# Mask, slope and maximum of the first attention written by one bf16 matmul; exact scores on 64 rows

## The chip, the cores and the metric

One core of one Trainium2 chip runs the whole program. The time is the device time of one execution in microseconds; lower is better. TensorE (PE) does matmuls into PSUM (eight banks of 512 f32 columns), VectorE (DVE), ScalarE (ACT) and GpSimd (POOL) do the rest, SyncE issues transfers. All engines run their own instruction streams and meet at semaphores.

## What is computed

For each of 32 images of 256 x 256: a Haar transform over three levels whose bands are weighed by learned factors, then a two-layer network on 257 tokens (a class token and the 256 rows) of 256 features. The part that the change touches is the first attention:

```
q = rmsnorm(x @ wq.T) * q_norm_w      # 16 heads of 64
k = rmsnorm(x @ wk.T) * k_norm_w      # 4 heads of 64, each used by 4 query heads
v = x @ wv.T
scores = q k^T / 8 + slope[h] * (key - query)
masked where key > query or key < query - 128      # -inf
y = softmax(scores) @ v ;  h = h + y @ wo.T
```

Behind it follow a feed-forward layer with FP8 rounding, a second attention of 16 heads of 16 with rotary positions, and a mixture of experts, whose routed part uses global token order and runs once at the end.

## The kernel before

One image is one pass through six parts: `token` (Haar and its weights), `first` (layer norm, q/k/v projections of the first attention, and its row maxima), `att0` (exact scores, softmax, context, output projection), `middle` (feed-forward, then projections and row maxima of the second attention), `att1` (the second attention itself) and `last`. Each part is a generator on every engine with a fixed number of steps (`STRETCHES`), and `weave` writes the parts of different images into one stream by those steps: `att0(i)` goes with `middle(i-1)`, `last(i-2)` and `token(i+1)`, then `att1(i-1)` goes with `first(i+1)`. The order on each engine is therefore fixed at build time; only semaphores hold it up. Tokens are handled in three tiles of 86, 86 and 85; a query tile sees a window of keys (`KR0`, 471 columns for a head in all), a key tile a window of queries (`QR0`, 470 columns).

The softmax is shifted by a rough row maximum, computed ahead from bf16 q and k:

- In `first`, DVE scales k and q by the norms (L1482). A key head serves an even and an odd query head, which sit in rows 0 to 63 and 64 to 127 of the q tile; so k is stored in 8 tiles of `qk`, each with one half of its rows zero, and every score matmul runs over all 128 rows. ACT copies k (L1196) and q (L1200) to bf16 in `qkb`.
- TensorE computes a rough head in three bf16 matmuls into one of the banks 5, 6, 7. DVE adds the slope and mask table `biasq` and takes the row maximum with three `tensor_tensor_reduce` (L1491), each followed by a read of its accumulator. Three transposes (L783) turn the maxima, and ACT writes their negative to `shift0` (L1204).
- In `att0`, `score(h)` puts the exact transposed scores of a head into bank 0 or 1: three f32 matmuls, each with a bf16 matmul behind it that adds the negative maximum (`identb` times `shift0`). DVE adds slope times distance and mask from `relm` and writes SBUF (L1505, `pre`); ACT takes the exponential of that (L1213, `pr0`). `score(h)` waits for the bias of head h-2. Context (`t_vx`) and sums (`t_sumsel`) are matmuls on column tiles of the array. The reciprocal of the sums (L1523) is spread to the rows by eight f32 matmuls of `sumback`, with two banks in turn; DVE multiplies y0 by each (L1510), and `wo0` projects.

An f32 matmul is two instructions (two passes) in the profile. L677 is the line of the helper through which nearly all matmuls go, so the tiles tell them apart. In the end the second expert weight (`ew2`) is loaded over `biasq`.

Of the kernel before, what the change touches and what calls it, by code (L numbers as in the profile page):

```python
# [24 lines left out]
ALU = mybir.AluOpType  # L25
# [8 lines left out]
P = 128  # L34
# [20 lines left out]
W2 = 471  # L55
MASKED = -1e30
# [119 lines left out]
def build_tower(nc, a, out):  # L176
    with ExitStack() as ctx:
# [51 lines left out]
        relm = table("relm", [TT, W0])  # L229
        biasf = sb("biasq", [P, H * W2], BF16)  # L230
        biasq = biasf[:, :].rearrange("p (h n) -> p h n", h=H)
# [24 lines left out]
        relq = rec[0:TT, 0:W2]  # L256
        loads.append((relq, a["relq"]))
# [16 lines left out]
        qk = sb("qk", [P, 16, TP])  # L274
# [89 lines left out]
        rsum_wide = signal("rsum_wide", 8)  # L364
        y0_ready = signal("y0_ready", 8)
# [53 lines left out]
        def inside(host, at, shape):  # L419
# [33 lines left out]
        ew2 = biasf[:, :].bitcast(F32)[:, 0:NE * 256]\  # L453
            .rearrange("p (g n) -> p g n", g=NE)
# [31 lines left out]
        SETUP_DVE = 48  # L486
# [15 lines left out]
        def _(sp):  # L502
# [9 lines left out]
            sp.dma_start(ew2, a["ew2"]).then_inc(experts_loaded, 16)  # L512
# [162 lines left out]
        def _(pe):  # L675
# [46 lines left out]
            def first(i):  # L722
# [46 lines left out]
                for h in range(H):  # L769
                    if h % 8 == 0:  # L770
                        pe.wait_ge(qk0_bf16.sem, qk0_bf16.at(i, 3 + h // 8))
                    j, g = h // 2, h // 4
                    if h >= 3:
                        pe.wait_ge(rowmax0.sem, rowmax0.at(i, h - 2))
                    for (t0, tn), (k0, kn), kc in zip(TILES, KR0, KC0):
                        m = mm(PS[0:tn, 5 + h % 3, kc:kc + kn], qkb[:, j, t0:t0 + tn],
                               qkb[:, 8 + 4 * (h % 2) + g, k0:k0 + kn])
                    m.then_inc(rough0.sem, 1)
                    if h % 2:
                        yield  # L780
# [1157 lines left out]
```

## Time and profile before

| | |
|---|---|
| median of 3 runs | 5972.07 us (5956.99 to 6020.44) |
| profiled execution, own time | 5972.07 us |
| its span | 5970.3 us |
| mean granted clock of TensorE | 0.883 |
| PE, DVE, ACT, POOL busy | 86%, 56%, 28%, 13% of the span |

A granted clock of 1.00 is 2.4 GHz and 0.50 is 1.2 GHz; a value between them in a stretch is a mixture in time. The images in their steady state follow each other within 163.8 to 177.1 us. Busy time of PE is that of its matmul records, which are modelled at their ends, so differences of start times are read where a matmul's price matters.

### The profile page before, as it was taken

To read this page: it belongs to the slowest core of one execution; us is meant where nothing else is said; L and a number is where in the kernel's file an instruction comes from. 1 tells how busy PE (TensorE), PEld (TensorE's weight loads), DVE (VectorE), ACT (ScalarE), POOL (GpSimd) and SP (SyncE) were. 2 spreads that over 40 slices of the span, in tenths; PEclk is the share of its full clock that TensorE was granted. 3 is DMA by queue.
4 is the path that set the end of the run, shared out by engine and by line. 5 is a ranking of instruction groups with operands and counts; after the bars stand their busy time and mean duration, and the time that the engine had idled before them with its cause. 6 is when DMAs were issued, how large, how long until landed. Compare 5 with 4: busy or idle time off the path is not lost.

```text
span 5970.3 us, 93344 instructions
## 1 busy us (share of the span) xinstructions
PE 5147.1 (86%) x35108; PEld 3757.7 (63%) x35108; DVE 3328.1 (56%) x11156; ACT 1647.5 (28%) x3617; POOL 768.5 (13%) x1764
## 2 busy tenths in 40 slices
PE   4788898998988898889898889999888898988477
PEld 3566666666666666666666666666666666665355
DVE  4555555566556555566555555665555556555433
ACT  1232233222322333222322232233223322231100
POOL 1201111111111111111011111110111111100000
PEclk9798899989888999998988999898889989887677
DMA  1000000000000000000000000000000000000000
GB/s 54 4 3 4 3 5 5 5 5 5 3 5 3 5 5 5 5 5 5 3 5 3 5 5 5 5 5 3 5 3 4 5 5 3 3 1 4 24 0 0
DMA packets 18932, 33.10 MB, mean 6 GB/s; under 512 B 3102, under 2 KB 12560, under 8 KB 17856
## 3 DMA queue, kind: packets, MB, share of 16 engines
q1 hardware_dynamic: 10048, 18.85, 1.0%
q10 hardware_dynamic: 8448, 8.42, 0.5%
q8 instruction: 275, 4.51, 0.3%
q14 instruction: 161, 1.32, 0.1%
HBM read 18.78 MB, written 8.50 MB: 5 GB/s over the span
## 4 chain that ended last, share of the span: by engine, by line
PE 63%; DVE 27%; ACT 4%; issue 4%; DMA 0%; SPq 0%; POOL 0%; DVEq 0%; POOLq 0%; ACTq 0%
PE PS L677 63%; DVE t_mtok L1612 4%; DVE t_qkb L1597 2%; DVE t_qk L1482 2%; DVE PS L1491 2%; ACT t_h L1173 1%; DVE t_y L1510 1%; ACT t_qkb L1196 1%; DVE t_smalla L1414 1%; DVE t_qr L1587 1%; DVE t_mtok L1491 1%; DVE t_att L1505 1%; DVE t_qr L1585 1%; DVE t_sq L1583 1%; DVE t_smalla L1415 1%
## 5 line engine op out<-in xcount | busy, mean ns | idle before, releaser
L677 PE MATMUL PS<-t_shift,t_identb 128*128 128x256 bf16 (+4 forms) x2592 | 675.2, 263 | 0.0
L677 PE MATMUL PS<-t_qr,t_km 128*128 128x256 f32 x2048 | 655.6, 417 | 0.0
L677 PE MATMUL PS<-t_qk 128*86 128x214 f32 (+2 forms) x3072 | 647.0, 321 | 0.4 <-DVE t_att L1505 0.4
L677 PE MATMUL PS<-t_qkb 128*128 128x256 bf16 (+3 forms) x2560 | 397.1, 281 | 147.2 <-ACT t_qkb L1200 77.3
L1491 DVE CUSTOM_DVE_ANT_0 PS<-PS,t_biasq 86x86 f32<-86x86 f32 (+2 forms) x1536 | 435.2, 352 | 106.6 <-PE PS L677 106.3
L1213 ACT ACTIVATE t_att<-t_att 86x470 f32<-86x470 f32 x512 | 303.5, 593 | 646.5 <-DVE t_att L1505 615.3
L677 PEld LDWEIGHTS PS<-t_qk 128*86 128x86 f32 x3072 | 421.6, 169 | 93.1 <-issue 23.1
L677 PEld LDWEIGHTS PS<-t_qkb 128*86 128x86 bf16 (+2 forms) x2560 | 216.9, 127 | 349.7 <-ACT t_qkb L1200 89.1
L1639 DVE TENSOR_SCALAR t_km<-t_qr,t_headmask 128x256 f32<-128x256 f32 x512 | 205.2, 429 | 407.8 <-PE PS L677 406.8
L1505 DVE SCALAR_TENSOR_TENSOR t_att<-t_relm,PS 86x470 f32<-86x470 f32 x512 | 326.9, 639 | 179.9 <-PE PS L677 104.2
L677 PEld LDWEIGHTS PS<-t_qr,t_km 128*128 128x128 f32 x2048 | 358.4, 208 | 103.0 <-issue 31.2
L1278 ACT ACTIVATE t_att<-PS 128x512 f32<-128x512 f32 x512 | 304.7, 595 | 291.2 <-PE PS L677 290.4
L1612 DVE TENSOR_REDUCE t_mtok<-PS 128x2 f32<-128x512 f32 x512 | 345.9, 680 | 2.2 <-PE PS L677 2.1
L677 PEld LDWEIGHTS PS<-t_shift,t_identb 128*86 128x86 bf16 (+2 forms) x2592 | 307.9, 119 | 57.6 <-ACT t_shift L1204 0.8
L609 POOL TENSOR_TENSOR t_sq<-t_sq 128x258 f32<-128x258 f32 x256 | 173.2, 677 | 1287.3 <-ACT t_sq L1186 1286.6
L677 PE MATMUL PS<-t_att,t_vx 86*64 86x214 f32 (+2 forms) x3072 | 287.3, 326 | 1.1 <-ACT t_att L1213 1.1
L677 PE MATMUL PS<-t_y,t_wo 128*128 128x257 f32 x1024 | 288.0, 404 | 0.0
L667 POOL PARTITION_ALL_REDUCE t_u<-t_xnb x32 | 63.4, 1981 | 1678.3 <-DVE t_xnb L1432 1678.3
L677 PE MATMUL PS<-t_xna,t_wq 128*128 128x257 f32 x1024 | 273.8, 404 | 1.6 <-DVE t_xna L1432 1.6
L1482 DVE SCALAR_TENSOR_TENSOR t_qk<-t_qk,t_qkw,PS 128x257 f32<-128x257 f32 (+1 forms) x512 | 226.7, 480 | 71.8 <-PE PS L677 63.5
L677 PEld LDWEIGHTS PS<-t_att,t_vx 86*64 86x64 f32 x3072 | 211.0, 147 | 80.6 <-issue 42.2
L677 PEld LDWEIGHTS PS<-t_xna,t_wq 128*128 128x128 f32 x1024 | 192.2, 202 | 53.7 <-issue 14.1
(305 smaller groups left out, 9274.7 us busy)
## 6 DMA issues: line engine op xcount, KB each, us to landing
t_img<-in_x SPq DMA_DIRECT2D x32, 256.0 KB, 2.6
out_tokens<-t_osb ACTq DMA_DIRECT2D x32, 172.0 KB
out_tokens<-t_osb ACTq DMA_DIRECT2D x32, 85.0 KB
t_wq<-in_wq SPq DMA_DIRECT2D x1, 1024.0 KB
t_wo<-in_wo SPq DMA_DIRECT2D x1, 1024.0 KB
t_wq<-in_ew SPq DMA_DIRECT2D x1, 1024.0 KB, 5.0
t_wo<-in_ew SPq DMA_DIRECT2D x1, 1024.0 KB, 7.6
t_biasq<-in_ew SPq DMA_DIRECT2D x1, 1024.0 KB, 10.8
```

Source lines behind the costliest of these rows:

```text
L609: add = G.tensor_tensor(into, into, sq[:, n, :], op=ALU.add)
L667: pool.partition_all_reduce(amax, n1.xn[:, :, :], P, ABSMAX).then_inc(absmax_done.sem, 1)
L677: return pe.matmul(o, l, r, start=start, stop=stop, skip_group_check=loose)
L1173: cp = A(dst, src, ACT.Copy)
L1213: A(pr0[:, h % 6, :], pre[:, h % 2, :], ACT.Exp).then_inc(probs0.sem, 1)
L1278: A(pr1[:, h % 8, :, :], PS[:, h % 2, :].rearrange("p (t n) -> p t n", t=2), ACT.Exp)\
L1482: V.scalar_tensor_tensor(qk[r, m, 0:T], qk[r, m, 0:T], qkw0[r, n:n + 1], PS[r, 4 + n // 8, 0:T], ALU.mult, ALU.mult)\
L1491: m = V.tensor_tensor_reduce(out=o, in0=o, in1=biasq[0:tn, h, kc:kc + kn], scale=1.0, scalar=-3e38, op0=ALU.add, op1=ALU.max, accum_out=mt ...
L1505: V.scalar_tensor_tensor(pre[:, h % 2, :], relm[:, :], SLOPES[h], PS[0:TT, h % 2, 0:W0], ALU.mult, ALU.add).then_inc(biased0.sem, 1)
L1597: V.tensor_scalar(kmb[:, h % 4, :], qr[:, 2 + h // 8, 0:256], headmask[:, h // 8, h:h + 1], None, ALU.mult).then_inc(kmb_ready.sem, 1)
L1612: V.tensor_reduce(mtok1[:, :, h:h + 1], PS[:, 4 + h % 2, :].rearrange("p (t n) -> p t n", t=2), axis=AX_X, op=ALU.max).then_inc(rowmax1.se ...
L1639: V.tensor_scalar(km[:, h % 4, :], qr[:, 2 + c, 0:256], headmask[:, c, h:h + 1], None, ALU.mult).then_inc(km_ready.sem, 1)
```

## The change

- Three bf16 tables replace `relm`, `biasq` and `shift0`. `maskw` (112 rows, 16 heads, 86 columns) holds for each head an identity in rows 0 to 85, three bf16 pieces of the slope, three of the slope times the row, and 16 rows of which one is ones (row 96+h for head h). `maskk` (92 rows, 471 columns) and `maskq` (112 rows, 470 columns) hold the mask, the distance and constants; ACT writes the negative maxima into rows 96 to 111 of `maskq`, in three pieces that follow the query windows. One bf16 matmul of a head's `maskw` with `maskk` or `maskq` then writes mask and slope (and, with `maskq`, the negative maximum) for the whole bank.
- k is stored in 4 tiles, with the same head in both halves of the rows. An exact head is the mask matmul and three f32 matmuls on its own 64 rows. ACT takes the exponential from PSUM; the DVE step and `pre` go. `score(h)` waits for the exponential of head h-2.
- Rough heads go in pairs: two mask matmuls into two banks (4 and 5, or 6 and 7), then six matmuls that alternate between the two halves of the rows. DVE takes three plain maxima over both banks.
- `sumback` goes in pairs on 64 rows each, and DVE multiplies two tiles of y0 at once; the projection is reordered to suit.
- `ew2` is loaded in two halves over `wp1` and `sumback`.

```diff
-        relm = table("relm", [TT, W0])
-        biasf = sb("biasq", [P, H * W2], BF16)
+        maskw = sb("maskw", [MK, H, TT], BF16)
+        maskq = sb("maskq", [MK, W0], BF16)
+        maskk = sb("maskk", [MR, W2], BF16)
...
-        qk = sb("qk", [P, 16, TP])
+        qk = sb("qk", [P, 12, TP])
...
@@ TensorE, first(i)
-                for h in range(H):
-                    if h % 8 == 0:
-                        pe.wait_ge(qk0_bf16.sem, qk0_bf16.at(i, 3 + h // 8))
-                    j, g = h // 2, h // 4
-                    if h >= 3:
-                        pe.wait_ge(rowmax0.sem, rowmax0.at(i, h - 2))
-                    for (t0, tn), (k0, kn), kc in zip(TILES, KR0, KC0):
-                        m = mm(PS[0:tn, 5 + h % 3, kc:kc + kn], qkb[:, j, t0:t0 + tn],
-                               qkb[:, 8 + 4 * (h % 2) + g, k0:k0 + kn])
-                    m.then_inc(rough0.sem, 1)
+                for j in range(8):
+                    if j % 4 == 0:
+                        pe.wait_ge(qk0_bf16.sem, qk0_bf16.at(i, 2 + j // 4))
+                    if j == 1:
+                        pe.wait_ge(qk0_ready.sem, qk0_ready.at(i, 12))
+                    if j >= 2:
+                        pe.wait_ge(rowmax0.sem, rowmax0.at(i, j - 1))
+                    b = 6 - 2 * (j % 2)
+                    for s in range(2):
+                        mm(PS[0:TT, b + s, 0:W2], maskw[0:MR, 2 * j + s, :], maskk[:, :], True, False, loose=True)
+                    for t, ((t0, tn), (k0, kn), kc) in enumerate(zip(TILES, KR0, KC0)):
+                        for s in range(2):
+                            r = slice(64 * s, 64 * s + 64)
+                            m = mm(PS[0:tn, b + s, kc:kc + kn], qkb[r, j, t0:t0 + tn], qkb[r, 8 + j // 2, k0:k0 + kn],
+                                   False, t == 2, loose=True)
+                    m.then_inc(rough0.sem, 1)
@@ TensorE, att0(i)
                 def score(h):
-                    j, g = h // 2, h // 4
+                    j, b = h // 2, h % 2
+                    r = slice(64 * b, 64 * b + 64)
                     if h >= 2:
-                        pe.wait_ge(biased0.sem, biased0.at(i, h - 1))
+                        pe.wait_ge(probs0.sem, probs0.at(i, h - 1))
+                    elif h == 0:
+                        pe.wait_ge(shift0_ready.sem, shift0_ready.at(i, 3))
+                    mm(PS[0:TT, b, 0:W0], maskw[:, h, :], maskq[:, :], True, False, loose=True)
                     for t in range(3):
                         (q0, qn), c0 = QR0[t], QC0[t]
-                        o = PS[0:TT, h % 2, c0:c0 + qn]
-                        mm(o, qk[:, 8 + 4 * (h % 2) + g, t * TT:(t + 1) * TT], qk[:, j, q0:q0 + qn], True, False)
-                        if h == 0 and t == 0:
-                            pe.wait_ge(shift0_ready.sem, shift0_ready.at(i, 1))
-                        m = mm(o, identb[:, h:h + 1].broadcast_to([P, TT]), shift0[:, q0:q0 + qn], False, True)
+                        m = mm(PS[0:TT, b, c0:c0 + qn], qk[r, 8 + j // 2, t * TT:(t + 1) * TT],
+                               qk[r, j, q0:q0 + qn], False, t == 2, loose=True)
                     m.then_inc(scores0.sem, 1)
...
+                for n in range(4):
+                    if n:
+                        pe.wait_ge(y0_ready.sem, y0_ready.at(i, n))
+                    for s in range(2):
+                        r = slice(64 * s, 64 * s + 64)
+                        m = mm(PS[:, s, 0:T], sumback[r, 2 * n + s, :], rsum[r, :])
+                    m.then_inc(rsum_wide.sem, 1)
...
@@ ScalarE
-                for r0, n in ((0, 8), (64, 12)):
-                    A(qkb[r0:r0 + 64, n:n + 4, :], qk[r0:r0 + 64, n:n + 4, 0:T], ACT.Copy).then_inc(qk0_bf16.sem, 1)
+                A(qkb[:, 8:12, :], qk[:, 8:12, 0:T], ACT.Copy).then_inc(qk0_bf16.sem, 1)
...
-                A(shift0[0:H, :], PS[0:H, 4, 0:T], ACT.Copy, scale=-1.0).then_inc(shift0_ready.sem, 1)
+                for (q0, qn), c0 in zip(QR0, QC0):
+                    A(maskq[96:MK, c0:c0 + qn], PS[0:H, 4, q0:q0 + qn], ACT.Copy, scale=-1.0)\
+                        .then_inc(shift0_ready.sem, 1)
...
-                    A(pr0[:, h % 6, :], pre[:, h % 2, :], ACT.Exp).then_inc(probs0.sem, 1)
+                    A(pr0[:, h % 6, :], PS[0:TT, h % 2, 0:W0], ACT.Exp).then_inc(probs0.sem, 1)
@@ VectorE
-                        m = V.tensor_tensor_reduce(out=o, in0=o, in1=biasq[0:tn, h, kc:kc + kn], scale=1.0,
-                                                   scalar=-3e38, op0=ALU.add, op1=ALU.max,
-                                                   accum_out=mtok[0:tn, t, h:h + 1])
+                        m = V.tensor_reduce(mtok[:, t, 2 * j:2 * j + 2], PS[0:TT, b:b + 2, kc:kc + kn], axis=AX_X,
+                                            op=ALU.max)
...
-                    V.scalar_tensor_tensor(pre[:, h % 2, :], relm[:, :], SLOPES[h], PS[0:TT, h % 2, 0:W0],
-                                           ALU.mult, ALU.add).then_inc(biased0.sem, 1)
```

## Rows read from the trace of the kernel before

**Rows 1.** page, busy time of each engine, and the engines' shares of the chain that ended last

```profile
PE 5147.1 (86%) x35108; PEld 3757.7 (63%) x35108; DVE 3328.1 (56%) x11156; ACT 1647.5 (28%) x3617; POOL 768.5 (13%) x1764
...
PE 63%; DVE 27%; ACT 4%; issue 4%; DMA 0%; SPq 0%; POOL 0%; DVEq 0%; POOLq 0%; ACTq 0%
```

**Rows 2.** stretches of one image each (start:end, length, then busy us of each engine)

```profile
2237.80:2401.70 163.90, 146.18 (x1068) 107.28 (x1068) 98.07 (x340) 50.44 (x112) 24.16 (x55) 0.95 0.02 4
...
3256.80:3430.80 174.00, 156.50 (x1067) 114.51 (x1067) 98.39 (x340) 50.45 (x112) 24.10 (x55) 0.87 0.02 4
```

**Rows 3.** timeline of PE, two exact heads running and what follows (start, us)

```profile
2912.04 0.53 PE L677 MATMUL PS<-t_qk 128*86 128x214 f32 x2
...
2913.05 0.56 PE L677 MATMUL PS<-t_qk 128*86 128x214 f32 x2
...
2914.10 1.10 PE L677 MATMUL PS<-t_h,t_ones 128*128 128x257 f32 x4
2915.04 0.52 PE L677 MATMUL PS<-t_qk 128*86 128x214 f32 x2
```

**Rows 4.** timeline of PE, tiled matmuls between others

```profile
2974.93 0.20 PE L677 MATMUL PS<-t_shift,t_identb 128*86 128x85 bf16 x1
2975.06 0.70 PE L677 MATMUL PS<-t_root,t_expand 32*128 32x257 f32 x2
2975.69 1.02 PE L677 MATMUL PS<-t_att,t_vx 86*64 86x214 f32 x12
2976.64 0.70 PE L677 MATMUL PS<-t_root,t_expand 32*128 32x257 f32 x2
2977.27 1.35 PE L677 MATMUL PS<-t_u,t_rotate 128*128 128x257 f32 x4
```

**Rows 5.** timeline of PE, the rough heads and the end of the second attention

```profile
2888.33 0.82 PE L677 MATMUL PS<-t_qkb 128*86 128x86 bf16 x9 [1.69 <-ACT t_qkb L1200]
...
2892.39 0.41 PE L677 MATMUL PS<-t_qkb 128*86 128x86 bf16 x3 [0.43 <-DVE t_mtok L1491]
...
2899.60 1.13 PE L677 MATMUL PS<-t_rsum,t_spread 16*128 16x257 f32 x4 [1.31 <-DVE t_rsum L1652]
...
2901.55 2.08 PE L677 MATMUL PS<-t_y,t_wp 128*128 128x257 f32 x4 [0.28 <-DVE t_y L1632]
```

**Rows 6.** groups by line and form on DVE and ACT

```profile
L1612 DVE TENSOR_REDUCE t_mtok<-PS 128x2 f32<-128x512 f32 x512 | 345.9, 680 | 2.2 <-PE PS L677 2.1
L1505 DVE SCALAR_TENSOR_TENSOR t_att<-t_relm,PS 86x470 f32<-86x470 f32 x512 | 326.9, 639 | 179.9 <-PE PS L677 104.2 <-issue 45.2 <-DVE t_dots L1442 25.3
...
L1482 DVE SCALAR_TENSOR_TENSOR t_qk<-t_qk,t_qkw,PS 64x257 f32<-64x257 f32 x256 | 123.5, 482 | 70.7 <-PE PS L677 63.5
...
L1414 DVE SCALAR_TENSOR_TENSOR t_smalla<-t_smalla 86x3 f32<-86x3 f32 x192 | 58.0, 302 | 6.6
...
L1414 DVE SCALAR_TENSOR_TENSOR t_smallb<-t_smallb 86x3 f32<-86x3 f32 x192 | 30.6, 159 | 6.6
...
L1196 ACT ACTIVATE t_qkb<-t_qk 64x1028 bf16<-64x1028 f32 x64 | 67.8, 1059 | 221.5 <-DVE t_qk L1482 220.8
```

**Rows 7.** whom PE waited for over the span (us in total, times, longest)

```profile
PE PS L677 <- ACT t_qkb L1200: 77.3, 29, 7.4
...
PE PS L677 <- DVE t_mtok L1491: 45.1, 98, 1.0
```

**Rows 8.** stretches of 24 us ahead of the rough maximum's copy, best and worst

```profile
2213.80:2237.80 24.00, 18.64 (x156) 11.11 (x148) 21.11 (x112) 6.41 (x9) 0.00 (x0) 0.97 0.01 1
...
4430.20:4454.20 24.00, 21.73 (x104) 12.26 (x103) 13.55 (x79) 0.98 (x2) 0.00 (x0) 0.57 0.00 0
```

**Rows 9.** timeline of DVE, first piece of two rough heads running

```profile
2889.69 0.28 DVE L1491 CUSTOM_DVE_ANT_0 PS<-PS,t_biasq 86x86 f32<-86x86 f32 x1
...
2890.53 0.28 DVE L1491 CUSTOM_DVE_ANT_0 PS<-PS,t_biasq 86x86 f32<-86x86 f32 x1
```

**Rows 10.** timeline of all engines at the start

```profile
31.37 7.43 DVE L1359 TENSOR_SCALAR t_biasq<-t_rec 86x471 bf16<-86x471 f32 x16 [21.40 <-DMA t_rec<-in_relq]
```

More of the change, by code:

```diff
@@ L55 @@
 W2 = 471
+MR, MK = 92, 112
 MASKED = -1e30
@@ L1356, in _ @@
             w8i, w8m, w8f, w8g = w8x[0].bitcast(I32), w8x[1].bitcast(I32), w8x[2], w8x[3]
-            for h in range(H):
-                setup(V.tensor_scalar(biasq[0:TT, h, :], relq, SLOPES[h], None, ALU.mult))
+            for t, src in stage:
+                setup(V.tensor_copy(t, src))
             setup(V.tensor_copy(identb[:, :], ident[:, 0:H]))
@@ L1524, in att0 @@
                 yield
-                for j in range(8):
-                    scale(j)
+                for n in range(4):
+                    scale(n)
+                    yield
                     yield
@@ L1846, in tables, with pieces @@
     t["cosT"], t["sinT"] = np.cos(ang).astype(np.float32), np.sin(ang).astype(np.float32)
-    relm = np.full((TT, W0), MASKED, np.float32)
-    for n, ((q0, qn), c0) in enumerate(zip(QR0, QC0)):
-        key, q = n * TT + np.arange(TT)[:, None], q0 + np.arange(qn)[None, :]
-        ok = (key <= q) & (key >= q - WINDOW) & (key < T)
-        relm[:, c0:c0 + qn] = np.where(ok, (key - q).astype(np.float32), MASKED)
-    t["relm"] = relm
-    relq = np.full((TT, W2), MASKED, np.float32)
-    for n, ((k0, kn), c0) in enumerate(zip(KR0, KC0)):
-        q, key = n * TT + np.arange(TT)[:, None], k0 + np.arange(kn)[None, :]
-        ok = (key <= q) & (key >= q - WINDOW)
-        relq[:, c0:c0 + kn] = np.where(ok, (key - q).astype(np.float32), MASKED)
-    t["relq"] = relq
+    def pieces(x):
+        out = []
+        for _ in range(3):
+            x = np.asarray(x, np.float64)
+            bits = x.astype(np.float32).view(np.uint32).astype(np.uint64)
+            top = ((bits + 0x7FFF + ((bits >> 16) & 1)) & 0xFFFF0000).astype(np.uint32).view(np.float32)
+            out.append(top)
+            x = x - top
+        return np.stack(out)
+    slope, row = np.array(SLOPES, np.float64), np.arange(TT)
+    maskw = np.zeros((MK, H, TT), np.float32)
+    maskw[row, :, row] = 1.0
+    maskw[TT:TT + 3] = pieces(slope)[:, :, None]
+    maskw[TT + 3:MR] = pieces(slope[:, None] * row)
+    maskw[96 + hd, hd, :] = 1.0
+    t["maskw"] = maskw.reshape(MK, H * TT)
+    maskq = np.zeros((MK, W0), np.float32)
+    maskk = np.zeros((MR, W2), np.float32)
+    for m, at, sign, spans, starts in ((maskq, QC0, -1.0, QR0, "q"), (maskk, KC0, 1.0, KR0, "k")):
+        for n, ((c0, cn), k0) in enumerate(zip(spans, at)):
+            mine, other = n * TT + row[:, None], c0 + np.arange(cn)[None, :]
+            key, q = (mine, other) if starts == "q" else (other, mine)
+            ok = (key <= q) & (key >= q - WINDOW) & (key < T)
+            m[0:TT, k0:k0 + cn] = np.where(ok | (q >= T), 0.0, MASKED)
+            m[TT:TT + 3, k0:k0 + cn] = sign * (other - n * TT)
+            m[TT + 3:MR, k0:k0 + cn] = -sign
+    t["maskq"], t["maskk"] = maskq, maskk
     p, col = np.arange(TT)[:, None], np.arange(NCOL)[None, :]
```

122 lines of the change are left out of this document (51 added, 71 removed).

## The prediction

> **What bounds the kernel now.** I read the page first. TensorE is busy 86% of the span and holds 63% of the chain that ended last; VectorE is busy 56% and holds 27%; ScalarE 4% [rows 1]. So two resources share the end: TensorE nearly everywhere, VectorE in places. I then cut the span into images, from one copy of the negative maximum (L1204) to the next. Two of these show what an image costs: 163.9 us at a granted clock of 0.95, and 174.0 us at 0.87, with the same number of matmuls [rows 2]. In slow time, counted at 1.2 of 2.4 GHz, that is 163.9 x 0.10 = 16 us against 174.0 x 0.26 = 45 us. The 10.1 us between them are 0.35 us for each microsecond at the low level. The clock therefore belongs in this forecast as much as any instruction.
>
> Then the timeline of TensorE, stage by stage. In `att0` it goes through the exact heads without ever waiting for one of them; it waits there for the normalisations of `middle` and `last`, woven into the same steps. At the end of `first`, while the rough maxima run beside the end of `att1`, VectorE is the slower one: a rough head takes it 0.84 us (2890.53 - 2889.69) [rows 9], and TensorE, which needs about 0.2 us a head (471 bf16 columns at 2.4 GHz), waits for it and for ScalarE's bf16 copies (0.43 and 1.69 us) [rows 5].
>
> **The change, part by part**, per image, at the high clock.
>
> (a) Exact heads on TensorE. Before, a head is 470 f32 columns in two passes at two cycles a column (0.783 us) and 470 bf16 ones (0.196): 0.98. Two in a row start 1.01 us apart [rows 3]. After the second, which ends on a bf16 matmul of 85 columns, the four passes of 257 columns behind it take 0.94 instead of 4 x 0.214 = 0.86: 0.08 us of their weight load shows [rows 3]. So a head costs some 1.10. After the change the columns are the same, but one matmul uses 112 rows and the others 64. That 64 of 128 rows is another shape of the array is seen at the nearest rows, the f32 matmuls on 32 rows: two passes of 257 columns (0.43 us) and the next matmul starts 0.63 us later, 0.20 over; the way in, behind a bf16 matmul of 85 columns (0.04), takes 0.13, or 0.09 over; twelve matmuls on halves of the columns take 0.95 where 0.78 would do if the two halves ran side by side throughout [rows 4]. I take 0.10 in and 0.20 out: 1.28 a head, 0.18 more than now, 16 x 0.18 = 2.9 us. Bounds: nothing for either turn (0.98 a head, -1.9 us), or 0.30 in and 0.20 out (1.48, +6.1). About 0.6 of it falls into waits that TensorE has anyway. Taken: +2.3.
>
> The Trainium skill, "TensorEngine Tiling (Array Packing)", section Key Properties, says that changing the tiling mode drains the engine, while changing tiles within a mode does not. The rows on 32 rows agree with a turn that costs; no row here has 64 rows. By the page the sum is the one taken; without turns it would be that of rival 3.
>
> (b) The bias leaves VectorE: 16 x 0.64 us [rows 6]. Nearly all of it lay beside TensorE's work. It shows where a bias fell inside a chain that TensorE waits for: the small step of the second normalisation's root (L1414) averages 302 ns in work set a and 159 in b, six of them an image, so 6 x 0.143 = 0.86 us [rows 6]; one more bias, 0.64, stands ahead of the rotations of `middle`. Taken: -1.5 (bounds 0 and -3).
>
> (c) The exponential now reads PSUM, and `score(h)` waits for the exponential of h-2 instead of its bias. Behind that wait stand all later matmuls of TensorE. The exponential of an odd head is one step ahead of the score that needs it, behind a copy of y0; copy and exponential take 1.0 us, less than the head that TensorE computes meanwhile. Taken: 0, up to +1.5.
>
> (d) The turned maximum is copied in three pieces instead of one before the first head may start: +0.2 (0 to 0.5).
>
> (e) `sumback` on 64 rows, two at a time: eight matmuls of 0.43 before, four pairs of about 0.73 with the turns, -0.5 on TensorE; VectorE's eight products become four of twice the size. That stretch is shared by both engines, so -0.3 (0 to -0.6).
>
> (f) The start of the rough part. Sixteen scalings of q and k (L1482, 0.48 each) become twelve, and of two ScalarE copies of k (1.06 each [rows 6]) one stays. The chain k scaled, k copied, first q copied shortens by about 2 us; TensorE's wait for it, 77.3 us over the run [rows 7], or 2.4 an image, is then nearly gone: -2.0 (0 to -2.4).
>
> (g) A pair of rough heads on TensorE: two masks of 471 bf16 columns (0.39), a turn in and out (0.3), six matmuls on alternating halves of the rows, 0.2 if they run side by side and 0.4 if not; I take 0.4, since six weight loads stand among them. 1.09 against 0.43 now, 8 x 0.66 = +5.3 (bounds 0.59 and 1.3 a pair: +1.3 and +7.0). VectorE needs less: three reductions of 172, 344 and 426 elements. The nearest row, 512 elements from PSUM in 0.68 us [rows 6], gives some 1.2 us for the three, started back to back, against 1.68 for two heads [rows 9]. It stops being the bound: its waits of 45.1 us over the run [rows 7], 1.4 an image, go, the last transposes come 0.6 sooner, and 0.5 of the 1.31 us in which TensorE waits for the reciprocal (L1652) is filled, 0.3 behind a VectorE product likewise [rows 5]; and with gaps that follow from these, 3.8 in all. Net of (f) and (g): +5.3 - 3.8 - 2.0 = -0.5. The work moves from VectorE into TensorE's idle time, and hardly shortens the stretch by itself.
>
> (h) Setup: 7.4 us of table work on VectorE [rows 10] become three copies of about 2.4, against 0.7 MB more to load: -3 once.
>
> Sum without the clock: +2.3 - 1.5 + 0 + 0.2 - 0.3 - 0.5 = +0.2 an image, x 31 = +6, and -3: 5975 against this execution's own 5972.1 (its span 5970.3 and 1.8 around it), which is also the median of the three runs.
>
> (i) The clock. Ahead of each L1204 I took the 24 us that hold the rough part, for nine images: granted 0.57 to 0.97, mean 0.75 [rows 8], so 12 us at the low level in each, though TensorE had run at the high level until it began to wait there. In the image shown it waited 1.69, 0.43 and 1.31 us [rows 5] and then worked at the low level through the projection (four passes from 2901.55, 2.08 us where the four of [rows 3] take 1.10). The change fills just these waits with matmuls. I expect half of the low time there to go: 6 us x 0.35 = -2.1 an image, -66 in all. Bounds: none and all of it (-4.2). The Trainium skill, "TensorE: Matmul & The Clock Gate", section The HAM clock gate, has the same direction: the low clock is the default and activity releases it. This trace agrees in that the level falls after waits.
>
> Forecast: 5975 - 66 = about 5905 us, 1.1% less.
>
> **The rivals.** (1) The clock is as low as before in the rough part, or falls elsewhere by as much: TensorE stands still at more places in `att0` once its heads have turns between them. Then the sum without it, 5975. For it: the low spells behind the normalisations in `att0` are untouched. Against: the filled waits. (2) Slower: the turns of shape cost more. The change adds 27 turns in the exact heads (16 from mask to scores, 11 back, as five heads are followed by a tiled matmul anyway), 8 for sumback and 16 in the rough part: 51 an image, priced at 0.17 on average. Each 0.04 more costs 2 us an image, 63 in all; at 0.21 the forecast's gain is gone, and at 0.27 the time is 5905 + 160 = 6065. For it: the way in behind a long matmul has no row here, and it then exposes a weight load that was hidden. Against: 0.20 is the largest excess among the rows [rows 4]. (3) The turns on 64 rows cost next to nothing and the halves run side by side: 16 x 0.3 less in (a), 8 x 0.3 less in (g), partly idle then: -6 an image, 5905 - 185 = 5720. Against: the rows on 32 rows; for it: other shapes may behave otherwise. (4) The change doesn't pair the rough halves at all: they write different banks and are issued alternately, so they can, but if not, that is the 0.4 already taken.
>
> **How the numbers follow.** Chances: forecast 0.40, rival 1 0.20, rival 2 0.25, rival 3 0.15. About 1% is what a measurement of this kernel can tell from no change; the three runs spread by that much (5957 to 6020). Faster by over 1% (below 5912): half and a bit of the forecast case, 0.22, rival 3 with 0.15, and a few of the rest: 0.42. Slower by over 1% (above 6032): most of rival 2, and rival 1 where the clock falls further in `att0`: 0.28. Within: 0.30. The range leaves out the far half of rival 3 and the far end of rival 2: 5760 to 6075.
>
> **What would show each step.** In the profile after: (a) exact heads 1.28 us apart when back to back, with TensorE's idle time in front of the f32 matmul; (b) no 302 in the first L1414 group; (c) a new line in which PE waits for the exponential, below 1 us an image; (f) PE's wait for the bf16 copies near zero; (g) rough pairs 1.1 us on TensorE and 1.2 on VectorE; (i) the 24 us windows at a mean near 0.87. The forecast is wrong if a turn costs far from 0.17 us, or if the clock moves by more than the turns do: 0.01 of granted clock over an image is 3.4 us at the low level, or 1.2 us.

## The result, and the profile after

| | before | after |
|---|---|---|
| median, 4 runs each | 5985.9 us (5956.99 to 6020.44) | 6355.76 us (6353.58 to 6362.98) |
| ratio, 95% interval | | 1.0617 [1.0555, 1.068] |
| profiled span | 5970.3 us | 6355.1 us |
| granted clock of TensorE | 0.883 | 0.818 |

The change made the kernel 6% slower; 5905 was forecast and 6075 was the end of the range. First the page: busy time by engine, then the engines' shares of the chain that ended last.

```profile
PE 5684.0 (89%) x34596; PEld 3863.8 (61%) x34596; DVE 2839.4 (45%) x8068; ACT 1588.4 (25%) x3649; POOL 753.0 (12%) x1764
...
PE 78%; DVE 16%; ACT 2%; issue 2%; SPq 0%; DMA 0%; POOL 0%; DVEq 0%; POOLq 0%; ACTq 0%
```

Against [rows 1], VectorE lost 489 us of work and 11 points of the chain, as meant. TensorE has 512 instructions fewer and is busy 537 us more, while it stands idle 152 us less (671.1 us of the span against 823.2). Three images in a row, from one copy of the negative maximum to the next:

```profile
2250.70:2427.90 177.20, 164.16 (x1051) 111.70 (x1050) 83.45 (x244) 48.55 (x113) 23.43 (x55) 0.85 0.01 4
2427.90:2608.70 180.80, 167.73 (x1051) 114.48 (x1051) 83.12 (x244) 48.59 (x113) 23.68 (x55) 0.84 0.01 4
2608.70:2793.40 184.70, 171.88 (x1051) 116.67 (x1052) 83.18 (x244) 48.60 (x114) 23.71 (x55) 0.82 0.01 4
```

Every image is longer than the slower one of [rows 2] (174.0 us at 0.87), and at a lower clock. Exact heads on TensorE, at the high clock:

```profile
2794.49 0.36 PE L680 MATMUL PS<-t_maskq,t_maskw 112*86 112x470 bf16 x1
2794.78 1.03 PE L680 MATMUL PS<-t_qk 64*86 64x214 f32 x6
2795.74 0.40 PE L680 MATMUL PS<-t_maskq,t_maskw 112*86 112x470 bf16 x1
2796.07 1.03 PE L680 MATMUL PS<-t_qk 64*86 64x214 f32 x6
2797.03 1.14 PE L680 MATMUL PS<-t_h,t_ones 128*128 128x257 f32 x4
2798.00 0.36 PE L680 MATMUL PS<-t_maskq,t_maskw 112*86 112x470 bf16 x1
```

Read the starts. From the mask to the first f32 matmul 0.29 us, where 470 bf16 columns need 0.20: 0.09 for the way in. From there to the next matmul 0.96, where six passes need 0.78: 0.18 for the way out. Heads are 1.25 and 1.29 apart, against 1.01 in [rows 3]; the four passes behind them take 0.97 against 0.94. Rough pairs and a `sumback` pair:

```profile
2949.57 0.60 PE L680 MATMUL PS<-t_maskk,t_maskw 92*86 92x471 bf16 x2 [0.55 <-ACT t_qkb L1215]
...
2952.48 0.56 PE L680 MATMUL PS<-t_maskk,t_maskw 92*86 92x471 bf16 x2
2952.97 0.41 PE L680 MATMUL PS<-t_qkb 64*86 64x86 bf16 x6
2953.30 0.60 PE L680 MATMUL PS<-t_maskk,t_maskw 92*86 92x471 bf16 x2
...
2889.20 0.70 PE L680 MATMUL PS<-t_rsum,t_sumback 64*128 64x257 f32 x4 [0.20 <-DVE t_y L1511]
2889.83 1.13 PE L680 MATMUL PS<-t_y,t_wo 128*128 128x257 f32 x4
```

A rough pair starts every 0.82 us (forecast 1.09), a `sumback` pair takes 0.63 (0.73). Groups by line and form, then whom TensorE waited for over the span (us, times, longest):

```profile
L1501 DVE TENSOR_REDUCE t_mtok<-PS 86x2 f32<-86x426 f32 x256 | 150.0, 586 | 0.0
L1501 DVE TENSOR_REDUCE t_mtok<-PS 86x2 f32<-86x344 f32 x256 | 128.0, 500 | 0.0
...
L1230 ACT ACTIVATE t_att<-PS 86x470 f32<-86x470 f32 x512 | 283.1, 553 | 274.7 <-PE PS L680 274.6
...
L680 PE MATMUL PS<-t_att,t_vx 86*64 86x214 f32 x1024 | 193.3, 465 | 0.9 <-ACT t_att L1230 0.9
...
L1501 DVE TENSOR_REDUCE t_mtok<-PS 86x2 f32<-86x172 f32 x256 | 82.4, 322 | 236.8 <-PE PS L680 236.8
...
L1426 DVE SCALAR_TENSOR_TENSOR t_smalla<-t_smalla 86x3 f32<-86x3 f32 x192 | 58.0, 302 | 6.6
```

```profile
PE PS L680 <- DVE t_mtok L1607: 48.5, 152, 0.6
...
PE PS L680 <- DVE t_y L1511: 23.7, 112, 0.8
...
PE PS L680 <- ACT t_qkb L1215: 14.9, 13, 4.4
...
PE PS L680 <- ACT t_maskq L1220: 1.5, 2, 0.7
...
PE PS L680 <- ACT t_att L1230: 0.9, 1, 0.9
```

The wait for the bf16 copies fell from 77.3 to 14.9 us [rows 7], and the matmuls of rough heads wait no more for a row maximum (45.1 before). The exponential that the new wait of `score` hangs on holds TensorE up once in the whole run, and there it is a context matmul (`t_vx`) that waits. All waits together are shorter than before, so they don't explain 385 us. Work that got longer is left. By its columns the change adds little: one mask of 471 bf16 columns a rough head, 512 x 471 / 2.4 GHz = 100 us. So the clock comes next, and the question is where it is low. Windows: first 24 us ahead of the copy of the negative maximum, two images of after; then 60 to 95 us behind it, two images of after.

```profile
2769.39:2793.39 24.00, 22.54 (x130) 11.41 (x129) 12.86 (x29) 1.09 (x4) 0.00 (x0) 0.73 0.00 1
...
1861.21:1885.21 24.00, 21.68 (x160) 10.97 (x152) 16.18 (x38) 5.37 (x9) 0.00 (x0) 0.93 0.01 2
...
2853.39:2888.39 35.00, 33.43 (x166) 20.36 (x164) 19.46 (x60) 5.38 (x12) 16.03 (x46) 0.56 0.03 8
2668.72:2703.72 35.00, 32.97 (x199) 21.04 (x198) 19.31 (x62) 6.77 (x15) 13.07 (x33) 0.71 0.01 3
```

The same 60 to 95 us in before:

```profile
2971.22:3006.22 35.00, 31.25 (x193) 20.10 (x191) 31.11 (x87) 5.70 (x12) 16.76 (x46) 1.00 0.03 8
2797.52:2832.52 35.00, 31.86 (x205) 21.24 (x202) 29.52 (x83) 5.71 (x12) 16.57 (x46) 0.90 0.03 9
```

This stretch holds the last two heads (66 and 70 us behind the copy), the rotations of the second attention and the first `sumback`. It was at the high level before and is mostly at the low one after. Counting the time at 1.2 GHz as 2 x (1 - clock) x length in such windows, mean of 25 to 27 images (us an image; the kernels below after are those of the experiments):

| | 24 ahead | 0 to 60 behind | 60 to 95 | rest | sum | image |
|---|---|---|---|---|---|---|
| before | 11.3 | 15.3 | 1.0 | 6.7 | 34.4 | 170.0 |
| after | 9.2 | 22.3 | 25.5 | 3.7 | 60.8 | 181.1 |
| ex128 | 7.6 | 14.8 | 2.7 | 6.0 | 31.1 | 166.9 |
| ex128_flat | 10.5 | 19.7 | 0.9 | 7.0 | 38.2 | 170.7 |
| ex128_turns | 9.2 | 18.4 | 20.3 | 5.7 | 53.6 | 179.2 |
| ex128_turns2 | 9.5 | 13.7 | 6.7 | 5.6 | 35.5 | 176.0 |
| ex128_turns_late | 10.0 | 18.4 | 0.3 | 6.9 | 35.6 | 169.7 |
| ex128_turns_early | 11.0 | 16.8 | 17.6 | 5.1 | 50.5 | 178.4 |
| ro128 | 3.9 | 14.9 | 30.2 | 3.9 | 53.0 | 177.4 |
| both128 | 3.9 | 14.8 | 12.0 | 4.3 | 35.0 | 168.2 |
| both128_fill | 5.5 | 2.4 | 2.9 | 2.5 | 13.3 | 160.8 |

Over the whole span the low time is 2 x 0.117 x 5970.3 = 1397 us before and 2 x 0.182 x 6355.1 = 2313 after. At the 0.35 us that the prediction read from [rows 2], these 916 us are 321 of the 385 us, and 64 are direct. That price comes from two images. A straight line through 27 images of a kernel (length of an image against its low time) has a slope of 0.39 in before and 0.43 in after; with these the 916 us are 357 to 394, and of the 385 at most 28 are left as direct. The clock has the larger part by either price; the split is a reading, not a measurement. The span without its low time, by the same 0.35, is called the direct time below: 5481 before, 5545 after.

### The profile page after: what moved, and what is told of

Its sections match the earlier page's. It is cut to its first block, busy times and chain, and to the rows that moved or that the text cites. A ratio compares the mean times of both kernels' runs of the same rounds, so it can differ in the third digit from the quotient of the medians.

```text
span 6355.1 us, 87854 instructions
## 1 busy us (share of the span) xinstructions
PE 5684.0 (89%) x34596; PEld 3863.8 (61%) x34596; DVE 2839.4 (45%) x8068; ACT 1588.4 (25%) x3649; POOL 753.0 (12%) x1764
## 4 chain that ended last, share of the span: by engine, by line
PE 78%; DVE 16%; ACT 2%; issue 2%; SPq 0%; DMA 0%; POOL 0%; DVEq 0%; POOLq 0%; ACTq 0%
PE PS L680 77%; DVE t_mtok L1607 3%; ACT t_h L1189 1%; DVE t_y L1511 1%; DVE t_qkb L1592 1%; DVE t_smalla L1426 1%; DVE t_rsum L1647 1%; DVE t_qk L1493 1%; DVE t_smalla L1427 1%; DVE t_smalla L1428 1%; DVE t_y L1789 0%; PE PS L731 0%; DVE t_y L1786 0%; DVE t_root L1428 0%; DVE t_root L1426 0%
## 5 line engine op out<-in xcount | busy, mean ns | idle before, releaser
L680 PEld LDWEIGHTS PS<-t_qk 64*86 64x86 f32 x3072 | 527.9, 188 | 258.5 <-issue 198.9
L680 PE MATMUL PS<-t_qk 64*86 64x214 f32 (+2 forms) x3072 | 678.8, 367 | 0.0
L1501 DVE TENSOR_REDUCE t_mtok<-PS 86x2 f32<-86x172 f32 (+2 forms) x768 | 315.7, 469 | 236.8 <-PE PS L680 236.8
L1607 DVE TENSOR_REDUCE t_mtok<-PS 128x2 f32<-128x512 f32 x512 | 345.1, 684 | 21.5 <-PE PS L680 15.1
L680 PE MATMUL PS<-t_qkb 128*128 128x256 bf16 (+3 forms) x2560 | 310.1, 279 | 48.5 <-DVE t_mtok L1607 48.5
L1230 ACT ACTIVATE t_att<-PS 86x470 f32<-86x470 f32 x512 | 283.1, 553 | 274.7 <-PE PS L680 274.6
L680 PEld LDWEIGHTS PS<-t_qkb 64*86 64x86 bf16 (+2 forms) x2560 | 145.6, 120 | 265.3 <-issue 135.6
L680 PE MATMUL PS<-t_shift,t_identb 128*128 128x256 bf16 (+1 forms) x1056 | 293.9, 278 | 0.0
L680 PE MATMUL PS<-t_maskq,t_maskw 112*86 112x470 bf16 x512 | 230.9, 451 | 1.5 <-ACT t_maskq L1220 1.5
L680 PEld LDWEIGHTS PS<-t_y,t_wo 128*128 128x128 f32 x1024 | 179.6, 195 | 68.5 <-issue 36.4
L680 PE MATMUL PS<-t_y,t_wp 128*128 128x257 f32 x512 | 216.3, 565 | 0.2
```

Source lines behind the costliest of these rows:

```text
L680: return pe.matmul(o, l, r, start=start, stop=stop, skip_group_check=loose)
L1230: A(pr0[:, h % 6, :], PS[0:TT, h % 2, 0:W0], ACT.Exp).then_inc(probs0.sem, 1)
L1501: m = V.tensor_reduce(mtok[:, t, 2 * j:2 * j + 2], PS[0:TT, b:b + 2, kc:kc + kn], axis=AX_X, op=ALU.max)
L1607: V.tensor_reduce(mtok1[:, :, h:h + 1], PS[:, 4 + h % 2, :].rearrange("p (t n) -> p t n", t=2), axis=AX_X, op=ALU.max).then_inc(rowmax1.se ...
```

## The experiments

Each ratio is against the kernel before on the same chip.

**1. Exact heads back on 128 rows (ex128).** Everything else of the change stays; k is copied by ScalarE into eight tiles with one half zero, in steps in which it was idle.

```diff
+                for n in range(2):
+                    r = slice(64 * n, 64 * n + 64)
+                    A(kpad[r, 4 * n:4 * n + 4, 0:T], qk[r, 8:12, 0:T], ACT.Copy).then_inc(kpad_ready.sem, 1)
+                    yield
...
-                        m = mm(PS[0:TT, b, c0:c0 + qn], qk[r, 8 + j // 2, t * TT:(t + 1) * TT],
-                               qk[r, j, q0:q0 + qn], False, t == 2, loose=True)
+                        m = mm(PS[0:TT, b, c0:c0 + qn], kpad[:, 4 * b + j // 2, t * TT:(t + 1) * TT],
+                               qk[:, j, q0:q0 + qn], False, t == 2, loose=True)
```

> The changed kernel with one thing undone: an exact head runs its three f32 matmuls over all 128 rows again, against a copy of k whose other half is zero (two more copies on ScalarE, in steps in which it is idle). The mask matmul, the exponential from PSUM and everything else stay. Theory A (the changes of array shape cost what the rows show, 0.25 us a head, and the lower clock in the second half of att0 comes with the 64-row heads): a head 1.00 us instead of 1.25, -4 us an image, and the low time an image goes from 57 us back to about 35, -7 us: near 6000 us. Theory B (the low clock has nothing to do with the exact heads, only the turns do): 6355 - 130 = 6225. Rival C (the exact heads' wait for the exponential, or the rough part, makes the loss): no change, 6340 to 6360.

5853.45 us, ratio 0.9759 [0.9684, 0.9835], clock 0.886. Its timeline of TensorE:

```profile
2709.29 0.36 PE L682 MATMUL PS<-t_maskq,t_maskw 112*86 112x470 bf16 x1
2709.49 0.96 PE L682 MATMUL PS<-t_qk,t_kpad 128*86 128x214 f32 x6
2710.30 0.36 PE L682 MATMUL PS<-t_maskq,t_maskw 112*86 112x470 bf16 x1
```

Mask to scores is 0.20, head to head 1.01: both pauses are gone. So the 64 rows of the exact heads cost 502 us and turn a gain of 2.4% into a loss of 6.2%. None of the three theories had this size; the nearest, A, said 6000. The gain lies in the waits: TensorE is busy for 5143.3 us here and 5147.1 in before. Direct time 5408, 137 below after, and 137 / 512 heads = 0.27 us. This agrees with the starts, but hangs on the 0.35: at the slope of 0.43, it is 0.12.

**2. The change of shape by itself (ex128_turns), and its control (ex128_flat).** One more matmul of a single column between mask and scores, which nobody reads: on 64 rows, or on all 112.

```diff
+                    mm(PS[0:TT, b, 480:481], maskw[0:64, h, :], maskq[0:64, 0:1], False, False, loose=True)
```
```diff
+                    mm(PS[0:TT, b, 480:481], maskw[:, h, :], maskq[:, 0:1], False, False, loose=True)
```

> As ex128, but between the mask matmul and the f32 matmuls of each exact head stands one bf16 matmul on 64 rows with one column, into a column that nobody reads: two turns of the array's shape a head, as in the changed kernel, while the f32 matmuls use 128 rows. Theory A1 (the turns themselves, with the standing still that they bring, lose the clock): near the changed kernel, 6300 or more. Theory A2 (it is the f32 work on half of the rows that keeps the clock low; a turn costs only its 0.12 us): 130 us or less above ex128.

> The version with the exact heads on 128 rows, plus the one-column bf16 matmul between mask and scores of each exact head, but over all 112 rows of the mask's operands, so that no head changes the row tile size. It is the control of the run in which that matmul stood on 64 rows (6228 us). Theory 1: the changes of the row tile size are the cause, each by a direct stall and by the clock; then this version takes about the time without the matmul, 5853 us, plus 16 x 32 x 0.03 us for the short matmul and its fixed cost: 5855 to 5900 us, clock 0.87 to 0.89. Theory 2: a short matmul that breaks up the stream costs this, whatever its rows; then about 6230 us at a clock near 0.84. The one-column result is overwritten and nobody reads it.

On 64 rows: 6227.67 us, 1.0388 [1.0309, 1.0467], clock 0.84. On 112 rows: 5976.97 us, 1.0009 [0.9976, 1.0041], clock 0.875. TensorE in the first, then in the second:

```profile
2720.07 0.49 PE L682 MATMUL PS<-t_maskq,t_maskw 112*86 112x470 bf16 x2
2720.49 1.03 PE L682 MATMUL PS<-t_qk,t_kpad 128*86 128x214 f32 x6
2721.36 0.49 PE L682 MATMUL PS<-t_maskq,t_maskw 112*86 112x470 bf16 x2
```

```profile
2796.91 0.37 PE L682 MATMUL PS<-t_maskq,t_maskw 112*86 112x470 bf16 x2
2797.13 1.01 PE L682 MATMUL PS<-t_qk,t_kpad 128*86 128x214 f32 x6
2797.98 0.61 PE L682 MATMUL PS<-t_qkb,t_w8b 128*128 128x257 bf16 x4
```

With the turn a head takes 1.29, without it 1.07. Of the 374 us that the column on 64 rows adds to 5853, 124 are the short matmul's, whatever its rows, and 250 the two changes of the row tile. (The four executions of ex128 spread over 45 us, so these parts are good to some tens.) Both runs missed their theories: 374 lies between the two of ex128_turns, and 5977 is above the 5855 to 5900 of theory 1 of ex128_flat and far under the 6230 of theory 2. The short matmul alone moves the clock, too: the low time is 38.2 us an image against 31.1. The Trainium skill, "TensorEngine Tiling (Array Packing)", Key Properties, has the direct half: a change of mode drains the engine. The trace agrees: 1.29 - 1.07 = 0.22 us for the pair here.

**3. Two turns more (ex128_turns2).** A second such column on 64 rows behind the first key tile.

```diff
+                        if t == 0:
+                            mm(PS[0:TT, b, 480:481], maskw[0:64, h, :], maskq[0:64, 0:1], False, False, loose=True)
```

> ex128_turns with a second one-column matmul on 64 rows in each exact head, behind the first of its three f32 products: four turns a head instead of two. The first pair cost 374 us over ex128, of which 16 x 32 x 0.28 us = 143 us is read from the head's spacing. If the price per turn is fixed: another 140 us from the spacing and, if the clock follows the share of standing still, about as much again: 6400 to 6600. If the clock falls at a threshold that is already passed: 6370.

6169.56 us, 1.0313 [1.0261, 1.0366], clock 0.876: below the version with half as many turns. The direct time did rise, 5555 to 5657, but the low time fell from 53.6 to 35.5 us an image. Neither theory had that (6370, or 6400 to 6600); "more turns, less clock" is refuted.

**4. The turns in four heads or in twelve (ex128_turns_late, ex128_turns_early).** The column of experiment 2 under `if h >= 12:` or `if h < 12:`.

> The version with exact heads on 128 rows, with the one-column 64-row matmul in heads 12 to 15 of each image only: 4 of the 16 pairs of changes of the row tile size. These heads lie 60 to 95 us behind the copy of the negative maximum, where the changed kernel's clock is newly low. Direct cost 4 x 32 x 0.28 us = 36 us. Theory 1: the clock is lost where these heads stand next to the root's wait and the rotations; then most of the clock's part is in this run: 6000 to 6100 us. Theory 2: each head's changes cost their own share of clock wherever they stand: 5853 + 374/4 = 5945 us, 5920 to 5970. Theory 3: only the sum of the whole image matters, past some point: under 5910 us.

> The complement: the one-column 64-row matmul in heads 0 to 11 of each image only, 12 of the 16 pairs of changes. Direct cost 12 x 32 x 0.28 us = 108 us. Theory 1 (the clock is lost at the late heads): 5960 us, 5940 to 6010. Theory 2 (each head its own share): 5853 + 374 x 3/4 = 6134 us, 6090 to 6170. If this and the run with the late heads alone add up to much less than 374 us over 5853, the two parts need each other.

Late: 5970.67 us, 0.9989 [0.9965, 1.0013], clock 0.878, 117 over ex128. Early: 6217.83 us, 1.0393 [1.0336, 1.0449], clock 0.849, 364 over. The stretch 60 to 95 us behind the copy, one image of early, then one of late:

```profile
2756.98:2791.98 35.00, 31.42 (x194) 19.95 (x193) 25.30 (x74) 5.37 (x12) 16.14 (x46) 0.80 0.03 9
```

```profile
2818.03:2853.03 35.00, 29.76 (x212) 18.83 (x207) 29.99 (x81) 5.37 (x12) 16.65 (x46) 1.00 0.03 8
```

In late, heads 12 and 13 have their turns just ahead of this stretch and 14 and 15 in it (54 to 66 us behind the copy), and its clock is 1.00. In early the last turn is 50 us behind the copy, and the clock is lower there. So the late heads aren't to blame: with turns in them the kernel takes what it takes with the column on full rows (5971 against 5977). It isn't a fixed share a head either: 117 + 364 = 481 against 374 for both, and early is above every theory (at most 6170). Twelve heads with turns already cost as much as sixteen.

**5. The same column in the kernel before (before_turns).**

```diff
+                        if t == 0:
+                            mm(PS[0:TT, h % 2, 480:481], onesb[0:64, 0:TT], w8b[0:64, 0, 0:1], False, False, loose=True)
```

> The kernel before with one thing added: one bf16 matmul on 64 rows with one column in each exact head, behind its first negative maximum, into a column that nobody reads. Two turns of the array's shape a head and nothing else of the change. By the pair of ex128 and ex128_turns (+374 us, of which 143 from the spacing of the heads): 5970 + 143 and what the clock does; granted 0.85 or lower and 6250 to 6350 if a turn in each head is what loses the clock, 6100 if the clock stays at 0.88.

6264.62 us, 1.0459 [1.0378, 1.054], clock 0.844, as expected. So a loss of this kind needs nothing else of the change. What the short matmul costs here on full rows was not run.

**6. The other 64-row shapes (ro128, both128, noturn).** ro128 is after with the rough heads on 128 rows; both128 has that and ex128; noturn has also `sumback` on 128 rows.

```diff
-                            m = mm(PS[0:tn, b + s, kc:kc + kn], qkb[r, j, t0:t0 + tn], qkb[r, 8 + j // 2, k0:k0 + kn],
+                            m = mm(PS[0:tn, b + s, kc:kc + kn], qkb[:, j, t0:t0 + tn],
+                                   qkb[:, 8 + 4 * s + j // 2, k0:k0 + kn],
...
-                        m = mm(PS[:, s, 0:T], sumback[r, 2 * n + s, :], rsum[r, :])
+                        m = mm(PS[:, s, 0:T], sumback[:, 2 * n + s, :], rsum[:, :])
```

> The changed kernel with the rough heads alone on 128 rows again (mask matmuls and plain maxima stay; ScalarE makes two half copies of k as in the kernel before, which puts 1.06 us back on the way to the first rough pair). Theory A: a pair takes TensorE 0.80 instead of 0.86 us, so nothing is gained on TensorE, and the copy costs up to 1 us an image: 6350 to 6390. Rival C (the rough part's turns make the loss): 6200 or less.

> Exact and rough heads over 128 rows, sumback still in pairs on 64 rows. It stands between ex128 (5853) and noturn (5923), which differ in two things. If the pairs of sumback are the better form (0.63 us for two against 0.86): 5870 to 5900, and the rough heads' second ScalarE copy and extra columns cost the rest. If the rough heads on 128 rows gain here as in ro128 (-116 against the changed kernel): 5740 to 5800.

> Exact heads, rough heads and sumback all over 128 rows; the mask matmul, the plain maxima over two banks, the exponential from PSUM and the paired products of y0 stay. No turn of the array's shape is left of those that the change added. Theory A: the gains of ex128 (-502 us against the changed kernel) and of ro128 (-116) add up, and sumback costs 0.2 us a pair more in a stretch that VectorE shares: 5720 to 5790 us. If turns matter only in att0: like ex128, 5850.

ro128: 6240.04 us, 1.0414 [1.0336, 1.0493], between its two theories. both128: 5903.98 us, 0.9837 [0.9759, 0.9916], nearer to its first theory (5870 to 5900). noturn: 5923.43 us, 0.9923 [0.9887, 0.9959], where 5720 to 5790 was expected. A rough pair in ro128:

```profile
2712.37 0.56 PE L680 MATMUL PS<-t_maskk,t_maskw 92*86 92x471 bf16 x2
2712.77 0.58 PE L680 MATMUL PS<-t_qkb 128*86 128x86 bf16 x6
2713.19 0.56 PE L680 MATMUL PS<-t_maskk,t_maskw 92*86 92x471 bf16 x2
```

0.82 us again, but shared out otherwise. On 64 rows it is 0.49 from the masks to the short matmuls and 0.33 from there to the next pair; on 128 rows 0.40 and 0.42. The halves save 0.09 on the six matmuls and lose it on the way in. The full shape is worth 116 us on top of after, but nothing on top of ex128 (5904 against 5853), and without any 64-row shape the time is no better. So turns of these two kinds aren't shown to cost anything, and the clock moves by as much for reasons that I can't name: both128 has 12.0 us of low time in the stretch where ex128 has 2.7.

**7. Work in the waits for the roots.** Eight bf16 matmuls of 255 columns, which nobody reads, ahead of each of five waits of an image for a root on VectorE: in after (fill), in before (before_fill), in ex128 (ex128_fill) and in both128 (both128_fill); sixteen in the last one (both128_fill16). The edit at the four layer norms, and at the norm of q and k in the second attention:

```diff
+                for _ in range(8):
+                    mm(PS[:, nm.mean_bank, 257:512], onesb[:, :], fillw[:, 0:255], True, True, loose=True)
                 pe.wait_ge(nm.root_done.sem, nm.root_done.at(i, 1))
...
+                pe.wait_ge(vlast_ready.sem, vlast_ready.at(i, 1))
+                for _ in range(8):
+                    mm(PS[:, 4, 257:512], onesb[:, :], fillw[:, 0:255], True, True, loose=True)
```

> The changed kernel with eight bf16 matmuls of 255 columns on 128 rows (0.85 us at the high clock) put in front of each of TensorE's waits for a reciprocal root: the four layer norms and the norm of q and k in the second attention. They write columns that nobody reads: pure extra work, 4.2 us an image. If the clock is lost at these waits and stays lost in the heads after them, the extra work pays: low time 57 us to 25 or less, 6355 - 250 to 350, about 6050. If the heads on 64 rows lose it by themselves: 6355 plus the part of the extra work that is longer than the waits, some 50 us: 6400.

> The kernel before with the same extra matmuls in front of the waits for a root, nothing else. If the low clock there begins at these waits, as in the changed kernel: low time 34 us an image to 20, less what of the extra work is longer than the waits: 5970 - 100 = 5870 (5820 to 5930). If it is lost elsewhere: 5990 or more.

> Exact heads over 128 rows, rough heads in pairs on 64 rows as in the changed kernel, and the eight extra matmuls at each of the five waits. The same extra work brought the kernel before from 5972 to 5840 (-133) and the changed one from 6356 to 6230 (-126). Same again: 5853 - 130 = 5720; if the rough heads on 64 rows are as good as on 128 when the clock is up, 5680 like both128_fill; if their turns cost, 5740 or more.

> Exact and rough heads over 128 rows, and eight extra bf16 matmuls of 255 columns in front of each of the five waits for a root (as in fill). fill was 125 us faster than the changed kernel, though it does 4 us an image more. With a granted clock near 0.91 there is less to win back: theory A expects 40 to 120 us below the same kernel without them, so 5640 to 5750; if the extra work only costs where the clock is already good, 5800 to 5850.

> both128_fill (5679 us, granted 0.936) with sixteen extra matmuls a wait instead of eight: 1.7 us each time, which is longer than most of these waits, 8.5 us of extra work an image in place of 4.2. The low time left is some 12 us an image, worth 4 us. If it all goes: -4 and up to +4 for the work that no longer fits into a wait: 5660 to 5800; I expect 5720, no gain.

| | without | with | ratio to before | clock |
|---|---|---|---|---|
| fill | 6355.76 | 6230.25 us | 1.0401 [1.0322, 1.0479] | 0.854 |
| before_fill | 5972.5 (same chip) | 5839.65 us | 0.9773 [0.9735, 0.9811] | 0.919 |
| ex128_fill | 5853.45 | 5746.52 us | 0.9587 [0.9515, 0.9659] | 0.921 |
| both128_fill | 5903.98 | 5679.47 us | 0.9504 [0.9465, 0.9542] | 0.936 |
| both128_fill16 | 5903.98 | 5744.21 us | 0.9584 [0.9512, 0.9655] | 0.94 |

The extra work is 40 x 255 / 2.4 GHz = 4.2 us an image, and every kernel got faster by it, by 107 to 224 us. The low clock really is time, then, and filling waits of 1 to 2 us gives part of it back. In after it gives back 125 us, between the two theories of fill (6050 and 6400), and the clock stays at 0.854. Twice the work buys little clock and takes 65 us more again (the two intervals just overlap). 800 us of both128_fill:

```profile
2000.00:2800.00 800.00, 737.45 (x5413) 540.18 (x5412) 409.03 (x1212) 256.24 (x577) 119.77 (x275) 0.96 0.02 4
```

both128_fill is the best version, 5% below the kernel before.

## Why the prediction was wrong

The step that failed is (i), the clock. It forecast -66 us from filled waits in the rough part and took the clock of every other stretch as unchanged; the clock cost about +321 (up to +394 by the slopes above).

- **(i)** The mechanism in its own place was half right: the low time in the 24 us fell from 11.3 to 9.2 us, not to 6. But `att0`, which (i) left as it was, went from 15.3 + 1.0 us of low time to 22.3 + 25.5. The prediction's last sentence named the danger (the clock moving by more than the turns do) and rival 1 had the mechanism (TensorE stands still at more places), but only with a clock as low as before.
- **(a)** A head at 1.28 is what is seen (1.25 and 1.29), with 0.09 in and 0.18 out. The term is still too small. It took the weight load that shows behind a head as part of the way out; it comes on top (0.97 against 0.94). The difference is (1.25 + 0.97) - (1.01 + 0.94) = 0.27 a head, not 0.18: +4.3 us an image instead of +2.9, 46 us over 32 images. ex128 gives the same 0.27 at the price of 0.35.
- **(b)** Its mark is absent: the first group of the small step is still at 302 ns (L1426, L1414 in [rows 6]), so that was never the bias. The gain was not there to take: ex128 has no bias either and a clock like before's, and TensorE waits there for the roots (`t_smalla`, `t_root`) and for the product behind the rotations (`t_klast`) as long as before, 107.0, 42.1 and 47.0 us over the run against 105.0, 40.8 and 44.8.
- **(c)** Right: one wait for the exponential in the run, of 0.9 us, and not by a score. **(d)** Right: 1.5 us in the run.
- **(e)** The pair is cheaper than forecast (0.63), but TensorE now waits 23.7 us over the run for the product (L1511), 0.7 an image. Four pairs are 2.5 us by their starts, eight matmuls of 0.43 were 3.4: with the wait about -0.2, near the -0.3.
- **(f)** Right: 62.4 us of waiting gone, 2.0 an image.
- **(g)** Price too high: 0.82 a pair, not 1.09, so +3.1 an image instead of +5.3. VectorE's three maxima are as forecast, six of them (two pairs) in 2.44 us, and their wait is gone:

```profile
2950.54 2.44 DVE L1501 TENSOR_REDUCE t_mtok<-PS 86x2 f32<-86x172 f32 x6 [0.55 <-PE PS L680]
```

  In return TensorE waits 48.5 us for the other maxima (L1607), of the second attention, which came to 21.1 before.
- **(h)** The three copies start within 1.5 us and take 2.5 together, as forecast:

```profile
31.10 0.88 DVE L1373 CAST t_maskw<-t_att 112x1376 bf16<-112x1376 f32 x1 [25.72 <-DMA t_att<-in_maskk]
31.90 0.82 DVE L1373 CAST t_maskq<-t_att 112x470 bf16<-112x470 f32 x1
32.63 0.81 DVE L1373 CAST t_maskk<-t_att 92x471 bf16<-92x471 f32 x1
```

Without the clock the sum was +3, and +64 was found at the 0.35, at most +28 at the slopes; either would have been inside the range. **Rival 2** had the sign, but not the way: a turn in the heads costs (0.09 + 0.18) / 2 = 0.14 us, under its 0.17, and yet the time is 290 us past the end it named. **Rival 3** fell with (a); its half for the rough pairs was nearer to the truth. **Rival 4**, that the halves don't pair, looks wrong but isn't settled: if the way out takes 0.18 here too, 0.15 of the 0.33 is left for 516 columns that need 0.215 one after another (an estimate from experiment 6 and the exact heads).

**What lowers the clock, and what stays open.** Shown: taking the changes of the row tile out of the exact heads, or putting them in, moves time and clock together (experiments 1, 2 and 5, and ro128 against both128). Not shown: that each change lowers the clock by itself, as ex128_turns2 has more of them and a higher clock. Most of the new low time lies from head 14 on. Just ahead of that TensorE waits for a root in both kernels. After, then before:

```profile
2856.10 0.92 PE L680 MATMUL PS<-t_ident,t_root 86*32 86x86 f32 x5 [1.11 <-DVE t_root L1428]
...
2858.00:2862.00 4.00, 4.00 (x22) 2.40 (x14) 0.67 (x5) 0.51 (x1) 0.00 (x0) 0.50 0.00 0
```

```profile
2969.88 0.56 PE L677 MATMUL PS<-t_ident,t_root 86*32 86x86 f32 x5 [1.24 <-DVE t_root L1416]
...
2972.00:2976.00 4.00, 4.00 (x28) 2.90 (x30) 2.42 (x12) 2.19 (x5) 0.00 (x0) 1.00 0.00 0
```

The same wait, 1.11 and 1.24 us: after it the clock is at 0.50 in one kernel and at 1.00 in the other. The wait alone doesn't decide. The Trainium skill, "TensorE: Matmul & The Clock Gate", A second HAM failure mode: psum-queue depth-cycling, tells of a kernel whose gate swings because TensorE idles briefly between groups of matmuls; ex128_turns beside ex128_flat (clock 0.84 and 0.875), which differ in the drains, agrees with that, while ex128_turns2, with more drains and 0.876, doesn't. Not explained: why twelve heads with turns lose as much as sixteen, why two turns more give clock back, and why both128 has more low time in that stretch than ex128. One observation bears on it: an image falls into a repeating pattern, with its low spells at the same places. In ex128_flat five images in a row last 170.7 us, in ex128_turns_early they last 177.5 or 180.7, in after 177.3, 180.8 and 184.7 follow each other over and over, in ex128 they last 159 to 173. A few microseconds of direct time then shift an image into another pattern, and its low time jumps. That this is how the clock's share comes about is argued, not shown.

## What to carry to other kernels

Don't change TensorE's row tile size inside a short repeated group without measuring it: here 0.27 us of direct cost in each of 512 heads (138 us) was the smaller part of a 502 us loss. On an engine that is near its bound, price every new pause twice, by itself and by the clock, and look at the granted clock of all stretches behind it, not only of those that the change touches. Where TensorE waits 1 to 2 us for a chain on another engine, a few matmuls that nobody reads can be worth more than they cost, as in all four kernels here; try it before rebuilding the chain, and try the amount.

## What the runs showed that I had not expected

- TensorE's busy time rose by 537 us though its added columns are worth 100 us at the high clock: the low clock and the drains both count as busy. Only differences of starts give a price.
- A single bf16 column a head, 512 of them, cost 124 us on the full rows and 374 on 64 rows; on 64 rows in the kernel before, 4.6% of the time.
- Two bf16 masks and six matmuls of 86 columns take 0.82 us both on halves of the rows and on all of them. On all rows the masks take 0.40, and the six short ones 0.42, twice what their 516 columns need (0.215 at 2.4 GHz).
- 4.2 us of extra matmuls an image made four kernels faster by 107 to 224 us.
